# A third buffer of split weights, an earlier split, and the gated product moved to DVE in one expert layer

### What is the reference?

```python
def _swiglu(h):
    x_glu = jnp.minimum(h[..., ::2], LIMIT)
    x_lin = jnp.clip(h[..., 1::2], -LIMIT, LIMIT)
    return x_glu * jax.nn.sigmoid(ALPHA * x_glu) * (x_lin + 1.0)
...
def body(acc, ew):
    w1, b1, w2, b2, we = ew          # w1: 512 x 2048, w2: 1024 x 512
    h = _swiglu(t @ w1 + b1)
    y = h @ w2 + b2
    return (acc + we[:, None] * y, None)
```

### Which lines change?

There are three buffers for split tiles in this layer (the third is a new pair of tiles in SBUF), used in turn. The splits of the tile two ahead are issued before the wait for the step's own product, and wait for the product of the step before. The gated product is an instruction of DVE between the clamp of `lin` and the making of `h`, and GpSimd has no work left in this block.

```diff
+        third = [sb(n, [P, KC, D], F32R)[:] for n in ("third_hi", "third_lo")]
+
+        def buffers(tile):
+            n = (tile - F0_W) % 3
+            return third if n == 2 else [c.w_hi[:, c.slot(F0_W + n)], c.w_lo[:, c.slot(F0_W + n)]]
+
+        def split_hi(act, tile, i):
+            act.wait_ge(c.w_used, i + (tile - 3 - RESIDENT + 1))
+            c.split_hi(act, tile, i, to=buffers(tile)[0])
+
+        def split_lo(dve, tile, i):
+            c.split_lo(dve, tile, i, to=buffers(tile)[1], hi=buffers(tile)[0])
...
-            @block.gpsimd
-            def _(pool):
-                with pool.Fori(0, W1 * E // 2) as j:
-                    for q in range(2):
-                        pool.wait_ge(sig_ready, j * 2 + (q + 1))
-                        pool.tensor_tensor(gated[:, q], glu[:, q], sig[:, q], ALU.mult).then_inc(gated_ready, 1)
...
                 def up(e, t, tile, i):   # ScalarE
                     s, q = e * W1 + t, t % 2
+                    split_hi(act, tile + 2, i)
                     c.wait_products(act, tile, i)
                     if t > 0 or not isinstance(e, int) or e > 0:
                         high(s - 1, (t - 1) % W1)
-                    c.split_hi(act, tile + 2, i)
...
                 def up(e, t, tile, i):   # VectorE
                     s, q = e * W1 + t, t % 2
+                    split_lo(dve, tile + 2, i)
                     c.wait_products(dve, tile, i)
...
                         low(s - 1, (t - 1) % W1)
-                    c.split_lo(dve, tile + 2, i)
                     dve.wait_ge(lin_ready, s * 2 + 2)
                     dve.tensor_scalar(lin[:, q], lin[:, q], LIMIT, -LIMIT, ALU.min, ALU.max).then_inc(lin_ok, 1)
+                    dve.wait_ge(sig_ready, s + 1)
+                    dve.tensor_tensor(gated[:, q], glu[:, q], sig[:, q], ALU.mult).then_inc(gated_ready, 1)
                     dve.wait_ge(lin_ok, s + 1)
                     dve.wait_ge(gated_ready, s + 1)
                     dve.scalar_tensor_tensor(h[:, q], lin[:, q], 1.0, gated[:, q], ALU.add, ALU.mult).then_inc(h_ready, 1)
...
                 def down(e, t, tile, i):   # VectorE
+                    split_lo(dve, tile + 2, i)
                     if t == W2 - 1:
                         c.wait_products(dve, tile, i)
...
                         dve.wait_ge(y_out, e * B + B)
-                    c.split_lo(dve, tile + 2, i)
```

More of the change, by code:

```diff
@@ L1401, in up @@
                 def up(e, t, tile, i):
-                    s, slot = e * W1 + t, c.slot(tile)
+                    s, (w_hi, w_lo) = e * W1 + t, buffers(tile)
                     pe.wait_ge(c.lo_ready, i + (tile + 1))
@@ L1410, in up @@
                             mm = three_passes(pe, c.psum[:, BH + 2 * (t % 2) + x % 2, T * (x // 2):T * (x // 2) + T],
-                                              (c.w_hi[:, slot, k, w], c.w_lo[:, slot, k, w]),
+                                              (w_hi[:, k, w], w_lo[:, k, w]),
                                               (c.xt_hi[:, k, :], c.xt_lo[:, k, :]), k == 0, k == KC - 1)
@@ L1415, in down @@
                 def down(e, t, tile, i):
-                    slot = c.slot(tile)
+                    w_hi, w_lo = buffers(tile)
                     pe.wait_ge(c.lo_ready, i + (tile + 1))
@@ L1424, in down @@
                             mm = three_passes(pe, c.psum[:, BY + b, :], (h_hi[:, KC * t + k, cols], h_lo[:, KC * t + k, cols]),
-                                              (c.w_hi[:, slot, k, :], c.w_lo[:, slot, k, :]),
+                                              (w_hi[:, k, :], w_lo[:, k, :]),
                                               t == k == 0, t == W2 - 1 and k == KC - 1)
```

### What did one profiled run look like?

The page is one execution under the profiler, slowest core; times in us unless marked ns, Lnnn a source line. Parts: engine busy times, 40 slices in busy tenths (PEclk is TensorE's granted clock), DMA queues, the critical chain, the costliest instruction groups (busy, mean ns, idle before and its releaser), DMA issues. The chain is left out here.

```text
span 2071.4 us, 37335 instructions
## 1 busy us (share of the span) xinstructions
PE 1838.5 (89%) x15780; PEld 1615.2 (78%) x15780; DVE 1319.8 (64%) x1605; ACT 907.7 (44%) x1340; POOL 250.2 (12%) x132
## 2 busy tenths in 40 slices
PE   4999999999856987999996998998699898889887
PEld 4888888889755766898885887887599886777775
DVE  5666667666657755878883446445569546587774
ACT  3434333433326332555452227225333434576774
POOL 0232232322210001222220000000200000000011
PEclk9999999999977997999997999999899999799998
DMA  5200000000031332554543110100145303477763
GB/s 208 93 22 22 12 22 11 22 22 2 1 127 61 132 134 89 177 173 173 178 167 127 32 31 4 41 21 2 67 165 183 120 21 124 175 292 266 282 247 129
DMA packets 38658, 216.28 MB, mean 104 GB/s; under 512 B 5344, under 2 KB 5600, under 8 KB 14832
## 3 DMA queue, kind: packets, MB, share of 16 engines
q1 hardware_dynamic: 37360, 205.76, 28.4%
q0 software_dynamic: 1152, 8.39, 1.1%
HBM read 213.61 MB, written 0.52 MB: 103 GB/s over the span
## 5 line engine op out<-in xcount | busy, mean ns | idle before, releaser
L149 DVE TENSOR_TENSOR w_lo<-raw,w_hi 128x2048 fp32r<-128x2048 f32 x132 | 301.3, 2291 | 129.5 <-ACT w_hi L141 123.0
L141 ACT CAST w_hi<-raw 128x2048 fp32r<-128x2048 f32 x130 | 246.7, 1908 | 240.1 <-PE psum L164 147.1
L162 PE MATMUL psum<-xt_hi,w_hi 128*128 128x256 f32 x976 | 285.2, 292 | 31.6 <-DVE w_lo L149 19.5
L163 PE MATMUL psum<-xt_lo,w_hi 128*128 128x256 f32 x976 | 281.1, 288 | 0.0
L164 PE MATMUL psum<-xt_hi,w_lo 128*128 128x256 f32 x976 | 280.9, 288 | 0.0
L162 PEld LDWEIGHTS psum<-xt_hi,w_hi 128*128 128x128 f32 x976 | 192.3, 197 | 38.8 <-issue 21.8
L163 PEld LDWEIGHTS psum<-xt_lo,w_hi 128*128 128x128 f32 x976 | 192.3, 197 | 0.2
L164 PEld LDWEIGHTS psum<-xt_hi,w_lo 128*128 128x128 f32 x976 | 192.0, 197 | 0.0
L1648 DVE TENSOR_REDUCE at_mx<-psum 128x2 f32<-128x512 f32 x128 | 79.6, 685 | 135.3 <-PE psum L1748 135.3
L162 PE MATMUL psum<-x_ct_hi,x_wk_hi 128*128 128x256 f32 x512 | 148.4, 290 | 4.4 <-DVE x_ct_lo L629 4.4
L163 PE MATMUL psum<-x_ct_lo,x_wk_hi 128*128 128x256 f32 x512 | 144.9, 283 | 0.0
(11 more groups left out here) (331 smaller groups left out, 4410.2 us busy)
## 6 DMA issues: line engine op xcount, KB each, us to landing
raw<-in_weights SPq DMA_DIRECT2D x174, 1024.0 KB, 4.9
x_raw<-in_ctx SPq DMA_DIRECT2D x32, 512.0 KB, 3.6
a_bv<-in_a_bv SPq DMA_DIRECT2D x1, 2048.0 KB, 7.2
x_cos<-in_cos SPq DMA_DIRECT2D x1, 1024.0 KB, 6.8
x_sin<-in_sin SPq DMA_DIRECT2D x1, 1024.0 KB, 8.8
residual<-in_x SPq DMA_DIRECT2D x1, 512.0 KB, 3.6
x_bias<-in_x_bo SPq DMA_DIRECT2D x2, 256.0 KB, 7.8
a_bias<-in_a_bo SPq DMA_DIRECT2D x2, 256.0 KB, 6.6
```

The source lines that it names most:

```text
L141: act.copy(to, self.raw[:, first % RAW]).then_inc(self.hi_ready, 1)
L149: dve.tensor_tensor(to, self.raw[:, first % RAW], hi.bitcast(F32), ALU.subtract)\
L162: pe.matmul(out, lhs[0], rhs[0], start=first, stop=False)
L163: pe.matmul(out, lhs[0], rhs[1], start=False, stop=False)
```

### What were the times without the change?

| stretch, us | length | PE busy | DVE busy | ACT busy | POOL busy | granted clock |
|---|---|---|---|---|---|---|
| whole span | 2071.4 | 1838.5 | 1319.8 | 907.7 | 250.2 | 0.95 |
| 805 to 880 | 75 | 69.75 | 58.58 | 39.69 | 18.41 | 1.00 |
| 880 to 950 | 70 | 66.50 | 55.99 | 37.11 | 17.15 | 1.00 |
| 950 to 1020 | 70 | 67.75 | 55.95 | 35.19 | 15.00 | 1.00 |
| 1020 to 1090 | 70 | 62.96 | 56.39 | 34.76 | 17.11 | 1.00 |

### What was predicted before the run?

The prediction took TensorE to set the pace (267.0 of 285 us busy). Gains of 14.0, 4 and 2.9 us, together 21.1, were counted as 18.5 us, giving 2057 us, range 2051 to 2065.

### Faster or slower?

New time over old: 0.9859, so faster.

The changed kernel takes 2046.62 us (median of four runs, 2045.11 to 2048.11) beside 2075.18 us for the kernel before (its three runs and a fourth of 2074.74 us). The ratio is 0.9859, with a 95% interval of 0.9844 to 0.9874: 28.6 us faster. The forecast was 2057 us with a range of 2051 to 2065, so the direction was right and the gain was half as large again as forecast.

What follows compares the result with a forecast made beforehand.

Steps and rivals of the forecast that it cites:

- the whole gain in the products: Ahead of up and down products: a third buffer lets the split start earlier, removing 14.0 us of TensorE waits but for a few.
- The last down: Before the last down product: a 4.21 us wait for the chain through split, gated product and clamp goes, 4 us.
- The exit: After the last product: DVE's split of a tile, 0.65 us of waiting and 2.29 of work, moves ahead, 2.9 us.
- The move of the gated product: In the last down's chain and on DVE: 2.12 us on POOL become about 0.69 on DVE, 32 more products, 22 us.
- the 0.69 that had been forecast: Clamp on DVE: 1.48 us against 0.69 for h, read as held up by POOL; without that DVE has 25 us less.
- The two terms priced by idle time alone: TensorE's waits ahead of the up and down products, 14.0 us, and before the last down, 4 us.
- the cut: Over the summed gain: 21.1 us counted as 18.5, as some of the 16 waits may turn into others.
- The forecast danger: DVE keeps 34.1 us of waits and adds sigmoid waits: 302 us would pace the stretch, 2086 us; slower given 0.02.

### Why was the prediction wrong?

**Main cause.** What took the stops out of the products is the order of the splits, not the third buffer. With the splits issued first in each step and nothing else changed, two buffers and the gated product on GpSimd included, the kernel took 2056.16 us (0.9907 of the time before), and the stretch from the first product to the last two downs fell from 281.06 to 263.12 us; with the whole change it is 262.90 us. Of the 27.0 us by which the stage of the experts got shorter, the order alone gives 15.9, the move of the gated product 0.4 on top of it, and the third buffer 10.7, nearly all of them at the end of the stage.

**The step that failed.** The prediction named two reasons why the split comes late: with two buffers it can't start before the step's own product is done, and on DVE it queues behind that step's other work. It then laid the whole gain in the products on the third buffer, which gives the split one more product's length. The wait for the buffer is there, but it did not bind: high and low split take 4.2 us, and an up product 5.76. What bound was the queue, as a ring of 6.95 us between DVE and ScalarE, in which the split stood behind the work on `h`, the expert's hidden values, and `h` behind the split before it. With three buffers, the gated product on DVE and the old order this stretch took 274.61 us, and with two buffers 274.67. So the direction came out right because the change brought the new order along with the buffer.

A rule of the Trainium skill fits the prediction's reading: Perfetto Trace Analysis, section Optimization Strategy, says that a gap which repeats on the engine that should be saturated can mean too few buffers for the next tile. Here the same gaps went with the same two buffers, by order alone; the measurement decides.

**The stops were worth more than their idle time.** The prediction priced the waits ahead of the products at the 14.0 us of idle that the profile shows, less some that might stay. None stayed, and the stretch lost 18.16 us. From the start of one matmul to the start of the next the 16 stops of the kernel before cost 16.5 us beyond the usual step (14.0 us of idle shown), and the first matmuls after a stop are slower: 0.35 to 0.50 us where 0.28 and 0.39 are usual. The gap that is shown begins at the end of the last matmul, in an up product 0.28 us after its start, while the next would have started 0.12 us after it. The Trainium skill, Perfetto Trace Analysis, section Tensor Engine Instruction, says that the profiler estimates the end of a matmul rather than observing it, which agrees with this.

**The last down was worth more than its wait.** The prediction counted 4 us (4.2 in its sum) for a wait of 4.21 us before the last product, and that went. But in the kernel before this product also ran at the lower clock level: the granted clock was 0.50 (1.2 GHz) from 1091 to 1094 us after that wait, and the product took 6.95 us from first to last matmul where 5.24 is usual. With the wait gone the clock stays at 1.00 and another 1.7 us are saved: 6.11 us in this part in all.

**The exit was right.** 2.9 us were forecast for the split behind the last product, and 2.73 us were measured. With that split alone put back behind the last product the stage is 4.2 us longer than with the whole change (281.22 against 277.06 us), and the kernel took 2050.42 us beside 2046.62, in two sessions whose intervals (0.9865 to 0.9898, and 0.9844 to 0.9874) just overlap. It costs more than 2.73 us there because the update of the residual, which stood ahead of this split in the kernel before, now stands behind it.

**The move of the gated product was right in its small parts and worth little.** It costs DVE 0.692 us each, as forecast. The clamp was indeed held up by GpSimd: it fell to 0.42 us, below the 0.69 that had been forecast. But with the new order the clamp is as short with the gated product on GpSimd, and the kernel then took 2047.35 us beside 2046.62, which the intervals (0.9851 to 0.9884, and 0.9844 to 0.9874) don't tell apart; the stage is 0.7 us longer. In the old order, where it cuts the ring from 6.95 to 6.58 us, the same move alone gave 7 us (2067.28 us).

**What the third buffer does.** With the order kept and the gated product on DVE it gives 10 us (2056.56 to 2046.62 us), nearly all at the end of the stage: the split of the next stage's first tile no longer stands between the last up product and the work on the last `h`, so that the last down no longer waits 3.2 us and runs at the full clock (6.3 us), and the split of the next stage's second tile leaves the exit (4.2 us). With the old order the third buffer gave 0.7 us in the stage, and a time that can't be told from that without it (2066.82 against 2067.28 us); the last down then still waited 3.51 us.

**The sum.** 14.0, 4.2 and 2.9 us made 21.1, cut to 18.5 for waits that might turn into others. Measured were 18.2, 6.1 and 2.7, together 27.0 us, and no new wait of TensorE took their place. The two terms priced by idle time alone were too small by 4.2 and 1.9 us, the cut took off 2.6 us that did go, and together this put the result below the range. The forecast danger, DVE pacing the stage at 302 us, stayed far away: the 34.1 us for which DVE idled ahead of the low splits (33.4 of them for the high part) are 19.6 us after (8.6 us for the two old buffers and 11.0 us for the third).

### What carries over to other kernels?

Before adding a buffer, follow the ring of waits between the engines once around and compare its period with the work that it feeds: here 6.95 against 5.76 us. If the instruction that feeds the bottleneck stands in its queue behind work that nobody waits for yet, moving it to the front can be most of the gain (here 15.9 of 27.0 us), and a further buffer then pays where the pipeline runs empty. Price a stop by the step between the starts of matmuls on both sides of it and look at the granted clock behind it, as its idle time is only part of the cost.

### What did the runs show of the hardware?

GpSimd and DVE hindered each other in the kernel before: the clamp took 1.517 us (median) where it takes 0.42 with GpSimd at rest, and GpSimd's product took 2.14 us where it takes 1.35 with only the last 0.19 us of the clamp beside it, and 1.30 with nothing of DVE's beside it. In the timeline it started while DVE's low split was running, and the clamp ended only after it:

```profile
939.33 2.29 DVE L149 TENSOR_TENSOR w_lo<-raw,w_hi 128x2048 fp32r<-128x2048 f32 x1 [1.11 <-ACT w_hi L141]
...
940.62 2.14 POOL L1325 TENSOR_TENSOR f_gated<-f_glu,f_sig 128x512 f32<-128x512 f32 x1 [4.80 <-ACT f_sig L1346]
...
941.54 1.51 DVE L1377 TENSOR_SCALAR f_lin<-f_lin 128x512 f32<-128x512 f32 x1
```

The Trainium skill, SBUF — State Buffer, section Who interferes with whom, calls the port pair that the two engines share an exclusive lock: a DVE instruction in a two-port mode, or with two inputs in SBUF, and a GpSimd instruction that reads SBUF block each other. These rows agree: GpSimd's product ends 1.14 us after the low split here (942.76 and 941.62), as it ends 1.16 us after the clamp where it starts beside the clamp's end, and the clamp here ends 0.29 us after GpSimd's product.

A single stop of TensorE of 3.2 to 4.2 us was followed by 1.7 to 2.8 us of loss at the lower clock in five kernels, the one before and four of the experiments: the product behind it took 6.94 to 8.08 us in place of 5.24. The shortest of these stops (3.22 us) lost the most, 2.8 us, and the longest (4.21 us) lost 1.7. The 16 short stops of the kernel before, 1.3 us at most, left the granted clock at 1.00.
